# A two-layer graph attention network with a quantised FFN: FFN rebuilt with its own result buffers, and half of the dense stage's second norm finished by ACT and an accumulating DMA

## The chip, the cores and the metric

The kernel runs on one core of a Trainium2 chip. The core has TensorE (PE), VectorE (DVE), ScalarE (ACT) and GpSimd (POOL), each with its own queue of instructions, and SyncE (SP), which here only starts transfers. They wait for each other by semaphores. DMA engines move data between HBM and SBUF, the on-chip memory; PE writes its results to PSUM. The metric is the time of one launch on the device in microseconds (us).

## The reference

Input: 10000 nodes with 768 features, 5000 edges (`src`, `dst`, sorted by `dst`). All norms go over the features of a node.

```
x  = x + GNN(layernorm(x))
x  = x + FFN(layernorm(x))

GNN: for two layers:
       hs, hd = h @ Ws + bs, h @ Wd + bd             (768 x 768, 8 heads of 96)
       e      = leaky_relu(hs[src] + hd[dst]);  logits = e . attn per head
       alpha  = softmax of logits over the edges with the same dst
       h      = layer_norm(elu(sum of alpha * hs[src] per dst) + h) * w + b
     then one more layer_norm with on_w, on_b
FFN: xq = round(clip(x / mean(alpha_a1), -8, 7));  x1 = gelu(xq @ wq1' * scale + b1)    (48 hidden)
     hq = round(clip(clip(x1, -10, 10) / mean(alpha_a2), -8, 7))
     x2 = hq @ wq2' * scale + b2                     (back to 768)
```

A node that receives no edge passes through all the norms of the GNN alone. Half or more of the nodes do.

## The kernel before

`gat_and_quantised_ffn` runs one stage after the other, with a barrier of all engines between two (`end_phase`). A stage is a software pipeline: `pipeline` calls a `body(i)` for i = first ... last, each engine has its own body, and `i.of(-3)` is the tile that began three bodies ago. Most bodies are written out; a stretch in the middle is a hardware loop of eight bodies, from the first multiple of eight above `TAIL` up to 32. The order on an engine is thus the order of the code in its `body`, and semaphores link the engines.

**Prologue** (to 63 us): weights are loaded, rounded and transposed, indices of the edges are sorted out.

**Dense stage** (63 to 587 us, line 520): all nodes, in 40 tiles of 2 x 128 rows (G = 2 halves g of 128 rows). It computes for each node what it would be without edges: layernorm, the norms of the two layers and the outer norm, plus x, and writes `h_table` (after the first norm) and `x_table`. A norm is two DVE instructions per half: (y + minus) * w (L652, L635, L621), where `minus` is the negative mean, then * rstd + b (L656, L639, L626). L656 and L639 also sum up their rows into `total`. ACT sums the rows of X (L697), takes the sums of squares of up to three levels with their accumulator output (L711, six instructions a body) and turns variances into roots by Ln and Exp (L701, L704). DVE makes `var` from the squares (L645) at about the middle of its body, `minus` from the sums (L667) near its end, and `rstd` at its end (L675). ACT's squares wait for `minus`; DVE's next `var` waits for the squares. The last instruction of a tile (L626) adds a PSUM tile pX, in which PE has put X and the outer bias (L600, L602); there is one pX, so PE begins the next only after L626. SP's queue holds, for each body: load X, store to x_table, store to h_table, store the statistics of the first norm.

**Edge layers** (587 to 1239 and 1239 to 1918 us, `edge_layer`): 40 tiles of 127 edges. GpSimd gathers rows of the source (XS) and of the destination (XD) by indirect DMA (L1056), ACT makes a float16 copy of each (XH, L1156), DVE the remainder (L1232), SP's DMA transposes them, PE multiplies by the weights. DVE works out softmax and weights HS (L1254), ACT copies them (VHI, L1165), PE sums per destination, ACT writes the result GA (L1200), DVE adds and norms (U, L1280 to L1342). GA's first row is carried to the next tile by a DMA (L_HS<-L_GA), which L1254 waits for. Only in layer 1 (`final`): two norms, two squares a body on ACT (L1170, L1173); then GpSimd adds x to U by a gathered, accumulating DMA (L1072), waits for it, and scatters U to `x_table` (L1087).

**Last stage, the FFN** (1918 to the end, line 737): again 40 tiles of 2 x 128 rows. SP loads fX from x_table. DVE takes mean and variance (L893, L897, L900), GpSimd makes scale and shift of them in four tiny operations (L799 to L805), ACT applies them (fY, L856), DVE clips and rounds (L904, L907), PE transposes (L821, 12 matmuls), ACT copies out (L864), PE multiplies by w1 (L829, 6 matmuls), ACT does gelu (L871), DVE clips and rounds (L912 to L920), PE multiplies by w2 in three bfloat16 parts (L839, 12 matmuls), ACT copies the result to fOC (L878), GpSimd adds it to fX (L795), SP stores fX.

## Time and profile before

| | us |
|---|---|
| median of 3 runs | 2218.13 (2215.67 to 2222.96) |
| the profiled execution | 2223.58 |
| its span | 2221.8 |
| busy in the span: DVE / PE / ACT / POOL | 1916.2 / 1724.9 / 1250.0 / 857.8 |

The rows come from the one profiled execution. Busy time of an engine says how full it is, not that it sets the end; that is seen where an engine runs without idle time and others wait for it. A releaser in a row (`<-`) is what ended the idle time before an instruction.

### The profile page before, as it was taken

How to read it: one execution, taken by the hardware profiler on the slowest of the kernel's cores; microseconds unless marked ns; L12 is line 12 of the kernel's file. 1: busy time of each engine (PE TensorE's matmuls, PEld its weight loads, DVE VectorE, ACT ScalarE, POOL GpSimd, SP SyncE). 2: the span in 40 equal slices, each digit the busy share in tenths (PEclk: the TensorE clock that was granted, in tenths of full speed). 3: DMA queues.
4: the chain of work that ended last, by engine and by line, in shares of the span. 5: the costliest groups of instructions: out<-in, count | busy, mean ns of one | idle time of the engine just before them, and what ended most of it. 6: DMA issues, size and time to landing. Idle time of an engine off the chain costs nothing. (4 is left out here: it accounts for less than half of the span.)

```text
span 2221.8 us, 31194 instructions
## 1 busy us (share of the span) xinstructions
PE 1724.9 (78%) x8259; PEld 847.5 (38%) x8259; DVE 1916.2 (86%) x3929; ACT 1250.0 (56%) x2962; POOL 857.8 (39%) x874
## 2 busy tenths in 40 slices
PE   0166666666599999999992799989999993189897
PEld 0011111111155555545551354445444551045453
DVE  6599999999569999999996389989899998399996
ACT  3566666665145555555553255655565564277775
POOL 0000000000264555555521224545445543388886
PEclk9998555555599999999996899999999996555655
DMA  5565656552375566656641767978888872446663
GB/s 185 194 200 187 199 188 196 190 189 115 114 163 110 127 137 134 136 124 139 139 98 50 176 104 136 157 131 154 141 157 150 156 141 59 145 185 227 229 233 121
DMA packets 341095, 339.67 MB, mean 153 GB/s; under 512 B 280039, under 2 KB 291216, under 8 KB 340962
## 3 DMA queue, kind: packets, MB, share of 16 engines
q1 hardware_dynamic: 309986, 228.56, 41.5%
q0 software_dynamic: 27520, 100.26, 18.5%
q10 hardware_dynamic: 3456, 9.44, 1.3%
q8 instruction: 40, 0.66, 0.1%
q14 instruction: 93, 0.76, 0.1%
HBM read 161.18 MB, written 123.78 MB: 128 GB/s over the span
## 5 line engine op out<-in xcount | busy, mean ns | idle before, releaser
L1103 PE MATMUL L_pZ<-W,L_hT 128*128 128x384 f16 x5760 | 1005.4, 330 | 0.0
L1103 PEld LDWEIGHTS L_pZ<-W,L_hT 128*128 128x128 f16 x5760 | 542.0, 99 | 397.2 <-issue 71.1
L602 PE MATMUL pX<-X,ident 128*128 128x384 f32 x320 | 260.0, 915 | 0.0
L600 PE MATMUL pX<-bias,pick 15*128 15x384 bf16 x160 | 78.1, 488 | 226.1 <-DVE Y L626 193.5
L1042 POOL MEMSET L_GA<- 1x768 f32 x2 | 1.5, 728 | 593.0 <-POOLq L121 593.0
L1200 ACT ACTIVATE L_GA<-L_pA,L_rs 128x96 f32<-128x96 f32 x720 | 167.8, 348 | 4.8 <-DVE L_rs L1293 4.3
L600 PEld LDWEIGHTS pX<-bias,pick 15*128 15x128 bf16 x160 | 15.7, 98 | 397.4 <-issue 249.6
L1099 PE MATMUL L_pZ<-bias,pick 15*128 15x384 bf16 x320 | 106.0, 331 | 62.7 <-DMA L_hT<-L_XH 62.7
L711 ACT ACTIVATE junk_sq<-Y,minus 128x768 bf16<-128x768 f32 x160 | 147.0, 920 | 6.8 <-DVE minus L667 6.8
L839 PE MATMUL fpO<-w2p,fHQ 65*128 65x384 bf16 x480 | 146.2, 487 | 2.0 <-ACT fOC L878 2.0
L711 ACT ACTIVATE junk_sq<-X,minus 128x768 bf16<-128x768 f32 x80 | 74.1, 927 | 129.9 <-DVE minus L667 129.9
L795 POOL TENSOR_TENSOR fX<-fOC,fX 128x1536 f32<-128x1536 f32 x40 | 137.4, 3435 | 18.8 <-ACT fOC L878 18.2
L1165 ACT ACTIVATE L_VHI<-L_HS 128x776 f16<-128x776 f32 x80 | 68.0, 850 | 131.9 <-DVE L_HS L1254 131.9
L1072 POOL DMA_INDIRECT L_U<-in_x_dram,L_idx_r x40 | 72.3, 1808 | 173.2 <-DVE L_U L1342 169.9
L1087 POOL DMA_INDIRECT h_table<-L_U,L_idx_o x40 | 47.3, 1183 | 212.3 <-DVE L_U L1334 212.3
L1187 ACT ACTIVATE L_vlog<-L_var 128x2 f32<-128x2 f32 x81 | 16.5, 203 | 198.4 <-DVE L_var L1287 198.4
L821 PE MATMUL fpT<-identb,fXQ 128*128 128x128 bf16 x480 | 55.0, 299 | 93.3 <-DVE fXQ L907 93.1
L1182 ACT ACTIVATE L_HS<-L_pZ 128x384 f32<-128x384 f32 x160 | 73.8, 477 | 84.5 <-PE L_pZ L1103 84.4
L893 DVE BATCH_NORM_STATS2 f_stats<-fX 128x6 f32<-128x384 f32 x160 | 77.6, 547 | 39.5 <-DMA fX<-x_table 30.2
L1121 PE MATMUL L_pA<-L_VHI,L_M 128*128 128x388 f16 x160 | 55.3, 346 | 60.0 <-DVE L_VLO L1268 60.0
L1156 ACT ACTIVATE L_XH<-L_XS 128x768 f16<-128x768 f32 x80 | 67.0, 838 | 61.2 <-DMA L_XS<-h_table,L_idx_s 24.2
L602 PEld LDWEIGHTS pX<-X,ident 128*128 128x128 f32 x320 | 79.1, 306 | 52.1 <-issue 52.1
(199 smaller groups left out, 3792.4 us busy)
## 6 DMA issues: line engine op xcount, KB each, us to landing
X<-in_x_dram SPq DMA_DIRECT2D x39, 768.0 KB, 6.6
h_table<-Y SPq DMA_DIRECT2D x39, 768.0 KB, 4.0
x_table<-Y SPq DMA_DIRECT2D x39, 768.0 KB, 4.7
fX<-x_table SPq DMA_DIRECT2D x39, 768.0 KB, 4.3
out_dram<-fX SPq DMA_DIRECT2D x39, 768.0 KB, 3.3
L_KR<-tile_rows SPq DMA_DIRECT2D x80, 64.0 KB, 3.2
L_hT<-L_XH SPq DMA_TRANSPOSE x320
stage<-in_L_gnn_Wsrc_dram ACTq DMA_DIRECT2D x12, 384.0 KB, 4.7
```

The lines of the kernel that those rows point to most:

```text
L600: eng.matmul(pX[:, g, h, 0:HALF], pick[:, 2 * L, :], bias[:, h * HALF:(h + 1) * HALF], start=True, stop=False)
L602: op = eng.matmul(pX[:, g, h, 0:HALF], ident[:, :], X[c][:, g, h * HALF:(h + 1) * HALF], start=False, stop=True)
L711: op = eng.activation(junk_sq[:, 2 * level + g, :], rows_in[b.slot(8)][:, g, :], ACT.Square, bias=minus[:, q, level, g:g + 1], accum_out=s ...
L795: eng.tensor_tensor(xb[:, :, :], OC[b.slot(2)][:, :, :], xb[:, :, :], ALU.add).then_inc(s_fin, 1)
L839: op = eng.matmul(pO[:, g, h, 0:HALF], HQ[q][:, g * P:(g + 1) * P], w2p[:, part, h * HALF:(h + 1) * HALF], start=part == 0, stop=part == 2)
L893: op = eng.bn_stats(stats[:, q, g, h, :], X[c][:, g, h * HALF:(h + 1) * HALF])
L1072: eng.indirect_dma_start(U[c][:, :], None, x_in, bass.IndirectOffsetOnAxis(ap=idx_r[:, c:c + 1], axis=0), bounds_check=N - 1, oob_is_err=F ...
L1099: eng.matmul(pZ[:, h, 0:HALF], pick[:, 2 * layer + side, :], bias[:, h * HALF:(h + 1) * HALF], start=start, stop=False, skip_group_check=True)
L1103: op = eng.matmul(pZ[:, h, 0:HALF], hT[side][part][slot][:, c, :], W[side][wpart][:, c, h * HALF:(h + 1) * HALF], start=False, stop=c == K ...
L1165: eng.activation(VHI[t.slot(2)][:, :], HS[t.slot(4)][:, :], ACT.Copy).then_inc(s_vhi, 1)
L1182: eng.activation(HS[t.slot(4)][:, h * HALF:(h + 1) * HALF], pZ[:, h, 0:HALF], ACT.Copy, scale=Z_SCALE).then_inc(s_hscopy, 1)
L1200: op = eng.activation(GA[q][:, a:z], pA[:, bank, a - bank * VH:z - bank * VH], ACT.Copy, scale=rs[:, q, h:h + 1])
```

## The change

- Dense stage: the second norm's product with rstd is left to ACT for half g = 0 (`activation` with `scale`, which also sums the row), and the bias norm_b[1] is added by an accumulating DMA from GpSimd's queue; `mean_b` corrects the mean for the bias. L626 now also sums its row. Two more squares a body on ACT (level MF, of the finished row) and three tiny copies make mean and 1/deviation of the FFN's norm for each node, and SP stores them in a new `ffn_table`. The third norm starts one body later; TAIL goes from 6 to 9.
- Edge layer 1: the same for rows that got an edge: ACT sums U after the gathered add (L1250 of the new kernel), takes a third square, two tiny copies make `so`, and GpSimd scatters `so` to ffn_table two bodies later. DVE waits for the squares ahead of its first U instruction. TAIL goes from 7 to 9.
- Last stage: ACT takes shift and scale from ffn_table (loaded as FS beside X), so DVE's statistics and GpSimd's four operations go. DVE adds PSUM and fX into own buffers fO. The hidden layer is written twice (112 rows), so that two parts of w2 and the three parts of its bias lie in one matrix w2a: 8 output matmuls a tile instead of 12. One of four clipping operations goes.
- Prologue: loads for the second copy of the hidden rows, and six DMAs that build w2a and w2b.

```diff
...
+                for rows_to, rows_from in ([(w2a[0:F, :], w2p[0:F, 0, :]), (w2a[64:FF, :], w2p[0:F, 1, :]),
+                                            (w2b[:, :], w2p[0:F, 2, :])] +
+                                           [(w2a[FF + j:FF + j + 1, :], w2p[64:65, j, :]) for j in range(3)]):
+                    eng.dma_start(rows_to, rows_from).then_inc(s_bplace, 16)
...
+                    if (b := i.of(-4)).inside(NB):
+                        c = b.slot(8)
+                        wait_apart(eng, s_passed, (s_n2, b.n + 1))
+                        eng.dma_start(Y[c][:, 0, :], norm_b[1][:, :], accum_op=ALU.add).then_inc(s_plusb[c], 16)
...
-                    if (b := i.of(-5)).inside(NB):
+                    if (b := i.of(-6)).inside(NB):
...
+                                y[:, g, :].rearrange("p (h d) -> p h d", h=2), rstd[:, p, G + M2 * G + g:G + M2 * G + g + 1],
+                                pX[:, g, :, 0:HALF], ALU.mult, ALU.add, accum_out=total[:, q, MF, g:g + 1])
...
+                        eng.wait_ge(s_c2, 2 * b.n + 2)
+                        eng.scalar_tensor_tensor(y[:, 1, :], y[:, 1, :], rstd[:, p, 2 * G + 1:2 * G + 2], norm_b[1][:, :],
+                                                 ALU.mult, ALU.add, accum_out=total[:, p, M2, 1:2]).then_inc(s_y2, 1)
...
-                    eng.tensor_scalar(minus[:, q, :, :], total[:, q, :, :], -1.0 / D, None, ALU.mult).then_inc(s_minus, 1)
+                    if (b := i.of(-7)).inside(NB):
+                        eng.wait_ge(s_x1, b.n + 1)
+                    if (b := i.of(-9)).inside(NB):
+                        eng.wait_ge(s_ffn, b.n + 1)
+                    eng.tensor_scalar(minus[:, q, 0:M2, :], total[:, q, 0:M2, :], -1.0 / D, None, ALU.mult).then_inc(
+                        s_minus, 1)
+                    eng.scalar_tensor_tensor(minus[:, q, M2, :], total[:, q, M2, :], -1.0 / D, mean_b[:, :], ALU.mult,
+                                             ALU.add).then_inc(s_minus, 1)
...
+                        eng.activation(y[:, 0, :], y[:, 0, :], ACT.Copy, scale=rstd[:, 1 - q, 2 * G:2 * G + 1],
+                                       accum_out=total[:, 1 - q, M2, 0:1]).then_inc(s_n2, 1)
+                    eng.wait_ge(s_minus, 2 * n + 2)
                     op = None
-                    for level, b in ((0, i), (1, i.of(-2)), (2, i.of(-4))):
+                    for level, b in ((MX, i), (M1, i.of(-2)), (MF, i.of(-7)), (M2, i.of(-5))):
                         if b.inside(NB):
-                            rows_in = X if level == 0 else Y
+                            rows_in = X if level == MX else Y
+                            if level == M2:
...
                         op.then_inc(s_sq, 1)
+                    if (b := i.of(-8)).inside(NB):
+                        eng.wait_ge(s_new, n + 5)
+                        wait(eng, s_fout[b.slot(2)], b.turn(2) * 16)
+                        op = eng.activation(ffn_stat[:, b.slot(2), :, 1], rstd[:, q, G + MF * G:2 * G + MF * G], ACT.Copy,
+                                            scale=step1[:, 1:2])
+                        op.then_inc(s_fr, 1)
+                        eng.wait_ge(s_fr, b.n + 1)
+                        for g in range(G):
+                            op = eng.activation(ffn_stat[:, b.slot(2), g, 0:1], minus[:, 1 - q, MF, g:g + 1], ACT.Copy,
+                                                scale=ffn_stat[:, b.slot(2), g, 1:2])
...
+            if (t := i.of(-8)).inside(ET) and final:
+                c = t.slot(4)
+                wait_apart(eng, s_passed, (s_so, t.n + 1))
+                eng.indirect_dma_start(ffn_table, bass.IndirectOffsetOnAxis(ap=idx_o[:, c:c + 1], axis=0), so[:, c, :],
+                                       None, bounds_check=N - 1, oob_is_err=False).then_inc(s_soput[c], 16)
...
                 op.then_inc(s_sq, 1)
+            if final and (t := i.of(-8)).inside(ET):
+                c = t.slot(4)
+                eng.wait_ge(s_new, t.n + 4)
+                wait(eng, s_soput[c], t.turn(4) * 16)
+                eng.activation(so[:, c, 1:2], rstd[:, p, 2:3], ACT.Copy, scale=inv_step).then_inc(s_sr, 1)
+                eng.wait_ge(s_sr, t.n + 1)
+                eng.activation(so[:, c, 0:1], minus[:, q, 2:3], ACT.Copy, scale=so[:, c, 1:2]).then_inc(s_so, 1)
...
                 eng.activation(root[:, q, :], vlog[:, q, :], ACT.Exp, scale=-0.5).then_inc(s_root, 1)
+            if final and (t := i.of(-6)).inside(ET):
+                eng.wait_ge(s_xr[t.slot(4)], t.turn(4) * 16 + 16)
+                eng.activation(junk_sum[:, :], U[t.slot(4)][:, :], ACT.Copy, accum_out=total[:, q, 2:3]).then_inc(
+                    s_xsum, 1)
...
+                if final and roots_due(i):
+                    eng.wait_ge(s_sq, i.of(-4).n + 1)
...
+                if final and (b := i.of(-6)).inside(ET):
+                    eng.wait_ge(s_xsum, b.n + 1)
+                if final and (b := i.of(-8)).inside(ET):
+                    eng.wait_ge(s_so, b.n + 1)
...
+                        eng.dma_start(FS[c][0:n, :, :].rearrange("p g d -> p (g d)"),
+                                      node_rows(ffn_table, b)).then_inc(s_x[c], 16)
...
-                                for part in range(3):
-                                    op = eng.matmul(pO[:, g, h, 0:HALF], HQ[q][:, g * P:(g + 1) * P],
-                                                    w2p[:, part, h * HALF:(h + 1) * HALF], start=part == 0,
-                                                    stop=part == 2)
+                                eng.matmul(pO[:, g, h, 0:HALF], HQ[q][0:FF + 3, g * P:(g + 1) * P],
+                                           w2a[:, h * HALF:(h + 1) * HALF], start=True, stop=False)
+                                op = eng.matmul(pO[:, g, h, 0:HALF], HQ[q][0:F, g * P:(g + 1) * P],
+                                                w2b[:, h * HALF:(h + 1) * HALF], start=False, stop=True)
...
+                    if (b := i.of(-5)).inside(NB):
+                        xb = X[b.slot(8)]
+                        eng.wait_ge(s_o, b.n + 1)
+                        wait(eng, s_out[b.slot(4)], b.turn(4) * 16)
...
+                            op = eng.tensor_tensor(O[b.slot(4)][:, g, :].rearrange("p (h d) -> p h d", h=2), pO[:, g, :, 0:HALF],
+                                                   xb[:, g, :].rearrange("p (h d) -> p h d", h=2), ALU.add)
+                        op.then_inc(s_fin, 1)
...
```

How the order changes, at three places.

ACT, one body in the middle of the dense stage, before:

```order
L697 ACTIVATE junk_sum,total<-X6 128x2x384 x2
L701 ACTIVATE vlog<-var 128x8
L704 ACTIVATE root<-vlog 128x8
L711 ACTIVATE junk_sq,square<-X6,minus 128x768 x2
L711 ACTIVATE junk_sq,square<-Y4,minus 128x768 x2
L711 ACTIVATE junk_sq,square<-Y2,minus 128x768 x2
L692 ACTIVATE stat<-minus 128x2
L693 ACTIVATE stat<-rstd 128x2
```

and with the change (Y4 is the half g = 0 of the tile four bodies back):

```order
L748 ACTIVATE junk_sum,total<-X0 128x2x384 x2
L752 ACTIVATE vlog<-var 128x10
L755 ACTIVATE root<-vlog 128x10
L760 ACTIVATE Y4,total<-Y4,rstd 128x768
L771 ACTIVATE junk_sq,square<-X0,minus 128x768 x2
L771 ACTIVATE junk_sq,square<-Y6,minus 128x768 x2
L771 ACTIVATE junk_sq,square<-Y1,minus 128x768 x2
L771 ACTIVATE junk_sq,square<-Y3,minus 128x768 x2
L782 ACTIVATE ffn_stat<-rstd,step1 128x2
L787 ACTIVATE ffn_stat<-minus,ffn_stat 128x1 x2
L743 ACTIVATE stat<-minus 128x2
L744 ACTIVATE stat<-rstd 128x2
```

The scaled copy stands between root and the squares, two squares more follow, then the three tiny copies.

ACT, the middle of a body of edge layer 1, before:

```order
L1165 ACTIVATE L1_VHI0<-L1_HS0 128x776
L1170 ACTIVATE L1_junk_sq,L1_square<-L1_U2,L1_minus 128x768
L1173 ACTIVATE L1_junk_sq,L1_square<-L1_U1,L1_minus 128x768
L1156 ACTIVATE L1_XH10<-L1_XD7 128x768
L1182 ACTIVATE L1_HS2<-L1_pZ 128x384 x2
L1187 ACTIVATE L1_vlog<-L1_var 128x2
L1190 ACTIVATE L1_root<-L1_vlog 128x2
L1200 ACTIVATE L1_GA0<-L1_pA,L1_rs 128x96 x4
```

and ACT with the change, at the same place (`so` holds what is scattered to ffn_table):

```order
L1210 ACTIVATE L1_VHI1<-L1_HS3 128x776
L1215 ACTIVATE L1_junk_sq,L1_square<-L1_U1,L1_minus 128x768
L1218 ACTIVATE L1_junk_sq,L1_square<-L1_U0,L1_minus 128x768
L1221 ACTIVATE L1_junk_sq,L1_square<-L1_U2,L1_minus 128x768
L1229 ACTIVATE L1_so<-L1_rstd,step1 128x1
L1231 ACTIVATE L1_so<-L1_minus,L1_so 128x1
L1201 ACTIVATE L1_XH10<-L1_XD2 128x768
L1238 ACTIVATE L1_HS1<-L1_pZ 128x384 x2
L1243 ACTIVATE L1_vlog<-L1_var 128x3
L1246 ACTIVATE L1_root<-L1_vlog 128x3
L1250 ACTIVATE L1_junk_sum,L1_total<-L1_U3 128x768
L1261 ACTIVATE L1_GA1<-L1_pA,L1_rs 128x96 x4
```

The third square and the two copies to `so` moved in ahead of XH1 (the float16 copy of XD), and the row sum ahead of GA.

DVE, one body of the last stage, before:

```order
L893 BN_STATS f_stats<-fX5 128x6 x4
L897 BN_AGGR f_mv<-f_stats 128x2 x2
L900 TENSOR_SCALAR f_var<-f_mv 128x2
L904 TENSOR_SCALAR fY0<-fY0 128x1536
L907 TENSOR_SCALAR fXQ0<-fY0 128x1536
L912 TENSOR_SCALAR fHG0<-fHG0 48x256
L914 TENSOR_SCALAR fHG0<-fHG0,step2 48x256
L917 TENSOR_SCALAR fHG0<-fHG0 48x256
L920 TENSOR_SCALAR fHQ0<-fHG0 48x256
```

and DVE with the change, at the same place:

```order
L930 TENSOR_TENSOR fO0<-fpO,fX0 128x768 x2
L936 TENSOR_SCALAR fY0<-fY0 128x1536
L939 TENSOR_SCALAR fXQ0<-fY0 128x1536
L945 TENSOR_SCALAR fHG0<-fHG0,step2 112x256
L948 TENSOR_SCALAR fHG0<-fHG0 112x256
L951 TENSOR_SCALAR fHQ0<-fHG0 112x256
```

The statistics are gone from its head; the add of the tile five bodies back stands there instead.

## Rows read from the trace of the kernel before

**Rows 1.** busy by stage: length, PE, PEld, DVE, ACT, POOL, clock, DMA, GB/s.

```profile
63.00:587.00 524.00, 318.86 (x480) 94.75 (x480) 484.18 (x914) 317.05 (x812) 0.00 (x0) 0.65 0.55 180
...
1239.00:1918.00 679.00, 579.50 (x3271) 305.36 (x3269) 579.10 (x1202) 364.11 (x959) 295.81 (x305) 0.93 0.73 132
1918.00:2221.80 303.80, 250.82 (x1200) 138.18 (x1200) 252.87 (x520) 210.95 (x281) 237.38 (x205) 0.56 0.54 203
```

**Rows 2.** timeline, DVE, dense stage: start, us, engine, line, operation, [idle <-releaser].

```profile
106.29 0.17 DVE L645 TENSOR_SCALAR var<-square 128x2 f32<-128x2 f32 x1 [1.36 <-ACT junk_sq L711]
...
110.29 0.17 DVE L667 TENSOR_SCALAR minus<-total 128x6 f32<-128x6 f32 x1
...
122.41 0.17 DVE L667 TENSOR_SCALAR minus<-total 128x6 f32<-128x6 f32 x1
```

**Rows 3.** timeline of DVE, a body of edge layer 1.

```profile
1543.53 0.96 DVE L1254 TENSOR_TENSOR L_HS<-L_HS 128x768 f32<-128x768 f32 x1
...
1548.75 0.95 DVE L1232 SCALAR_TENSOR_TENSOR L_XH<-L_XD,L_XH 128x768 f16<-128x768 f32 x1
...
1558.45 0.96 DVE L1254 TENSOR_TENSOR L_HS<-L_HS 128x768 f32<-128x768 f32 x1
```

**Rows 4.** timeline of PE, a body of the last stage.

```profile
2025.28 1.46 PE L821 MATMUL fpT<-identb,fXQ 128*128 128x128 bf16 x12 [0.43 <-DVE fXQ L907]
...
2028.07 4.02 PE L839 MATMUL fpO<-w2p,fHQ 65*128 65x384 bf16 x12
2032.20 1.46 PE L821 MATMUL fpT<-identb,fXQ 128*128 128x128 bf16 x12
```

**Rows 5.** busy time in 50 us of the last stage.

```profile
2000.00:2050.00 50.00, 48.92 (x216) 26.10 (x215) 45.30 (x96) 38.03 (x52) 42.96 (x36) 0.50 0.62 227
```

**Rows 6.** timeline of ACT, dense stage.

```profile
100.64 0.93 ACT L711 ACTIVATE junk_sq<-X,minus 128x768 bf16<-128x768 f32 x1 [2.45 <-DVE minus L667]
...
110.49 0.94 ACT L711 ACTIVATE junk_sq<-X,minus 128x768 bf16<-128x768 f32 x1 [2.06 <-DVE minus L667]
```

**Rows 7.** timeline of DVE, end of the dense stage.

```profile
574.20 1.94 DVE L626 SCALAR_TENSOR_TENSOR Y<-Y,rstd,pX 128x768 f32<-128x768 f32 x2 [1.30 <-PE pX L602]
...
584.39 1.94 DVE L626 SCALAR_TENSOR_TENSOR Y<-Y,rstd,pX 128x768 f32<-128x768 f32 x2 [5.05 <-PE pX L602]
```

**Rows 8.** DMA issues: destination, source, count, KB each, median us to landing.

```profile
stat_table<-stat SPq DMA_DIRECT2D x39, 2.0 KB, 4.0
```

**Rows 9.** timeline of POOL, edge layer 1.

```profile
1544.02 1.94 POOL L1072 DMA_INDIRECT L_U<-in_x_dram,L_idx_r  x1 [7.08 <-DVE L_U L1342]
...
1551.22 1.25 POOL L1087 DMA_INDIRECT x_table<-L_U,L_idx_o  x1 [1.48 <-DMA L_U<-in_x_dram,L_idx_r]
```

**Rows 10.** groups, last stage: xcount | busy us, mean ns | idle.

```profile
L893 DVE BATCH_NORM_STATS2 f_stats<-fX 128x6 f32<-128x384 f32 x160 | 77.6, 547 | 39.5 <-DMA fX<-x_table 30.2 <-DVE fHQ L920 9.3
L900 DVE TENSOR_SCALAR f_var<-f_mv 128x2 f32<-128x2 f32 x40 | 41.0, 1024 | 1.4
...
L795 POOL TENSOR_TENSOR fX<-fOC,fX 128x1536 f32<-128x1536 f32 x40 | 137.4, 3435 | 18.8 <-ACT fOC L878 18.2 <-issue 0.4
```

**Rows 11.** timeline of ACT, a body of edge layer 1.

```profile
1544.52 0.85 ACT L1165 ACTIVATE L_VHI<-L_HS 128x776 f16<-128x776 f32 x1 [0.79 <-DVE L_HS L1254]
...
1547.12 0.83 ACT L1156 ACTIVATE L_XH<-L_XD 128x768 f16<-128x768 f32 x1
...
1552.03 1.17 ACT L1200 ACTIVATE L_GA<-L_pA,L_rs 128x96 f32<-128x96 f32 x5
```

**Rows 12.** waits of DVE in edge layer 1: us in total, times, longest.

```profile
DVE L_HS L1254 <- DMA L_HS<-L_GA: 14.7, 8, 3.2
...
DVE L_HS L1247 <- issue: 7.4, 2, 4.4
```

**Rows 13.** timeline of POOL, end of edge layer 1.

```profile
1900.00 1.05 POOL L1087 DMA_INDIRECT x_table<-L_U,L_idx_o  x1 [4.82 <-DMA L_U<-in_x_dram,L_idx_r]
...
1909.00 1.04 POOL L1087 DMA_INDIRECT x_table<-L_U,L_idx_o  x1 [5.06 <-DMA L_U<-in_x_dram,L_idx_r]
```

284 lines of the change are left out of this document (138 added, 146 removed).

## The prediction

> **What bounds the kernel now.** I read the table by stage first, then the timeline of the busiest engine in one repeated body of each stage, then the waits. The reader should see in [rows 1] that the three stages which the change touches take 524 + 679 + 304 = 1507 of the 2221.8 us, and that each has its own limit. In the dense stage (63 to 587 us) DVE is busy 484 of 524 us. In edge layer 1 (1239 to 1918 us) PE and DVE are each busy 579 of 679 us. In the last stage (1918 to the end) PE is busy 251 and DVE 253 of 304 us, with GpSimd at 237, and TensorE's granted clock is 0.56, so mostly the 1.2 GHz level.
>
> Dense: two successive minus instructions stand 122.41 - 110.29 = 12.12 us apart [rows 2]. That body has no idle time on DVE, so DVE sets the pace. One row earlier shows the other limit, which the change will meet: var at 106.29 waited 1.36 us for ACT's squares. Edge layer 1: one body takes 1558.45 - 1543.53 = 14.92 us on DVE without a gap [rows 3]. Last stage: one body of PE runs from 2025.28 to 2032.20, 6.92 us back to back, and PE is busy 48.9 of 50 us at a clock of 0.50 [rows 4, 5]. There PE is the bound.
>
> **Dense stage.** DVE loses the second-norm product of tile half g=0. One costs 0.93 us: four of them and some small instructions fill the 4.00 us from var to minus [rows 2]. It gains one tiny minus, about 0.08. DVE alone would need 12.12 - 0.93 + 0.08 = 11.27 us. ACT gains the scaled copy (at most one square, 0.94), two squares for the FFN's statistics, and three tiny copies (about 0.45). ACT does its squares between minus and the next var, and DVE's var waits for them, so a loop over both engines exists: six squares took 106.29 - 100.64 = 5.65 us [rows 2, 6], eight take 7.53; var to minus takes 4.00 [rows 2]; minus to the first square takes 0.20 [rows 2, 6] plus 0.08. Sum 11.8 us. This is above 11.27, so ACT and DVE together take over as the bound and the gain is 0.3 us a body, not 0.85. The copy and the tiny ones lie between squares and minus, where ACT idled 2.06 us [rows 6]; they need 1.4, so they are covered with 0.6 to spare. If that cover is gone, each us more costs 40 us.
>
> Over about 33 full bodies this is -11 us. The third norm starts a body later, so bodies 4 to 7 are lighter; I put -5. The end is longer: there each last product waits for PE's copy of X into pX, and two of them stand 584.39 - 574.20 = 10.19 us apart [rows 7]. Tile 39 now needs one more such round, then squares, root, statistics and a small store (a 2 KB one lands in 4.0 us [rows 8]), together some +14 us. Dense: **-2 us**. The accumulating DMA is issued by GpSimd and has from the copy to the squares of the next body, about 18 us, less its wait; an indirect accumulate of the same 384 KB in layer 1 is waited for until 1551.22; its input was ready before DVE's product at 1543.53 and the issue began at 1544.02, so it lands in some 8 us [rows 3, 9]. It is hidden by 10 us. SP's queue now also waits for the FFN statistics at each body's end, and the X load stands behind that; it is issued two bodies ahead, so this is covered.
>
> A rule of the Trainium skill speaks against this part. The row shows a DVE instruction on 128x2 elements taking 1024 ns on average while GpSimd's add runs beside it [rows 10]. GPSIMD Engine Reference, section "Key points", says GpSimd shares its SBUF interfaces with VectorE and contends with instructions that read two SBUF inputs, which is what the dense stage's DVE products are. By that rule GpSimd's new DMA issues would cost DVE time here, and the stage would get longer instead of 2 us shorter; its mechanism and price are the slower rival's below.
>
> **Edge layer 0** changes in nothing that is on the path: 0 us.
>
> **Edge layer 1.** ACT's order changes (second excerpt of the order, above). VHI starts at 1544.52, 0.99 after DVE's product; two squares follow and the XH copy starts at 1547.12, so VHI plus squares took 2.60 [rows 11]. DVE wants that copy at 1548.75, 5.22 after its product [rows 3]. With a third square (0.92) and two tiny copies (about 0.34) ahead of it, the copy starts at 0.99 + 2.60 + 1.26 = 4.85 and ends 0.83 later, at 5.68. DVE then waits about 0.5 us in each of 31 bodies: +15 us. The DVE stall runs in series with everything else of the body, so nothing hides it.
>
> The row sum on ACT (at most 0.92) goes ahead of GA. ACT itself has the time, but GA's first row goes by DMA to the next tile, and DVE waited for that in 8 bodies, 14.7 us in all [rows 12]. These waits grow by about 0.7 each and some new ones appear: +5. The row sum also waits for GpSimd's gathered add to land: 7.7 after DVE's product [rows 3, 9], against a need at 8.5 + 0.5 = 9.0 [rows 3, 11]. It fits with 1.3 to spare. The new wait on the squares ahead of u is met by 1 us or more. GpSimd's extra scatter fits in its idle time in full bodies. With TAIL 9 the hardware loop of eight bodies runs two turns instead of three, so one of two jumps back goes; at two places DVE stood 7.4 us together without a releaser [rows 12], which I take for these: -4. At the end GpSimd alone sets the pace, 9.0 us a tile [rows 13]: gathered add, wait about 5, scatter. The extra scatter adds about 1.1 to each of five: +5. Then tile 39's sum, square, root, and statistics follow before the last scatter, +5. Layer 1: 15 + 5 - 4 + 10 = **+26 us**.
>
> **Last stage.** PE: 12 transposes and six hidden-layer products take 2028.07 - 2025.28 = 2.79 us; the 12 output products take 4.13 to the next body [rows 4]. Eight of them take 2.75, so PE needs 5.54 us a body at the same clock. DVE: its 253 us are 6.3 a body; out go the statistics (77.6 / 40 = 1.94), the var instruction stretched by GpSimd (1.02) and about 0.7 of small work (an estimate) [rows 1, 10]; in come two adds from PSUM. The nearest row is the product with a PSUM operand, 1.94 for two [rows 7]. DVE needs 4.6 to 4.8. GpSimd has nothing left, its 3.4 us add [rows 10] is gone. PE stays the bound: 5.54, a little less where the clock is briefly high; I take 5.45. DMA must move 1.57 MB in that time, 288 GB/s against 203 now at a share of 0.54 [rows 1], so a share of 0.77: enough. Filling and draining now take 303.8 - 39 x 6.92 = 34 us together; of this about 12 go with the statistics, GpSimd's chain of tiny operations behind them and its slow last add (an estimate). Stage: 39 x 5.45 + 22 = 235 us against 303.8: **-69 us**.
>
> Here, too, a rule is weighed. PE was busy 98% of 50 us, yet the clock stayed at 0.50 [rows 5]. The Trainium skill (TensorE: Matmul & The Clock Gate, "What's actually happening") says the throttled state is the default and activity releases it. By the row the stage takes 235 us; by the rule PE is out of the way and DVE's 4.8 gives 209.
>
> The first stage gets two more small loads in SP's queue ahead of the edge lists and some memsets; no row prices them alone, 0 to 2 us, I take +1.
>
> **Sum.** -2 + 26 - 69 + 1 = -44. The profiled execution took 2223.6 us; it lies 5.5 above the median of the runs, 2218.1. 2223.6 - 44 = 2179.6, and on the scale of the median **2174 us**.
>
> **Rivals.**
> *The clock rises in the last stage.* The array is used wider (112 rows or columns instead of 48 and 65). Then PE needs half and DVE's 4.8 is the bound: 39 x 0.65 = -25, so 2149 us. Against it stands the full PE at 0.50 in [rows 5]; the mean of 0.56 shows that it does rise at times. Chance 0.17.
> *Layer 1 turns into a chain over ACT.* If the gathered add lands 1.3 us later, ACT waits, GA, its DMA and DVE's next product all slip, and the row sum itself is on the path: +0.9 us x 31 = +28, so 2202 us. For it: the margin is small and DMA is busiest here, 0.73 [rows 1]. Chance 0.13.
> *The last stage is bound by transfers or hand-offs.* If 203 GB/s rises only to 250, a body takes 6.3 us: +33, 2207 us. Against it: 0.54 of the DMA time moves 203. Chance 0.08.
> *Slower than before.* GpSimd's DMA issues stop DVE in the dense stage, up to 1.94 us a tile as the longest issue in [rows 9] takes: 40 x 1.94 = +78, so 2252 us. It decides from 1.1 us a tile (44 / 40). Against it: in [rows 3, 9] DVE's product keeps 0.96 us beside such an issue. Chance 0.03.
>
> **How the numbers follow.** Forecast 0.59 with 2158 to 2192. The range 2142 to 2208 takes in the first rival and most of the second. About 0.3% can be told from no change here, 2211 to 2225: faster 0.95, same 0.02, slower 0.03.
>
> **What would show it.** Dense: minus to minus 11.8 us, DVE waiting for ACT's squares in each body, the last rounds 10.2. Layer 1: DVE's XH(XD) product waiting for ACT about 0.5 us in each body, period 15.4; a longer end on GpSimd. Last stage: PE without gaps, 5.5 us a body, clock near 0.5. A clock near 1 there, ACT waiting for the gathered add in layer 1, or DVE instructions of the dense stage above 1.01 us would make the prediction wrong.

## The result, and the profile after

The changed kernel took **2140.05 us** (median of 4 runs, 2128.70 to 2144.89), the kernel before, on the same chip, 2219.91 us (4 runs, 2215.67 to 2222.96). The ratio is 0.9634, with a 95% interval of 0.9592 to 0.9676: 80 us faster, where I forecast 44 and a range that ended at 2142. The profiled run is the fastest of the four, 2128.70 us with a span of 2126.6, so its trace lies some 11 us under the median; I use it for what happens inside a body, and take stage lengths from other runs too. Two launches below stand apart from the others of their kernel, at a lower granted clock, and have no part in a ratio: the profiled one of f12n_dve (2290.19 us against 2200.56 to 2204.40) and one of dnosq (5324.52 us).

Busy time by stage after the change (columns as in [rows 1], which they answer to; the second row is edge layer 0):

```profile
63.00:578.80 515.80, 310.61 (x480) 92.88 (x480) 462.32 (x986) 451.75 (x1178) 34.22 (x40) 0.56 0.70 213
578.80:1201.60 622.80, 567.92 (x3280) 303.91 (x3280) 552.25 (x1163) 335.04 (x880) 308.36 (x327) 0.96 0.61 126
1201.60:1921.60 720.00, 583.50 (x3280) 305.51 (x3280) 586.93 (x1218) 452.00 (x1206) 331.51 (x367) 0.92 0.69 132
1921.60:2126.60 205.00, 157.03 (x1040) 88.99 (x1040) 177.86 (x280) 153.48 (x201) 0.56 (x2) 0.88 0.84 301
```

The last row holds the surprise: 205.0 us against 303.2 (before, from its first load at 1918.6), with a granted clock of 0.88 where it was 0.56. The cuts between edge layers are not drawn at the same event in the two traces, so I count both layers together:

| stretch | forecast | two traces | in seven runs below that change only the last stage |
|---|---|---|---|
| first stage and dense, up to edge layer 0 | -1 | 589.7 to 578.8: -10.9 | end at 583.1 to 584.3 in six: about -6; at 579.7 in f12w_dve |
| both edge layers | +26 | 1328.9 to 1342.8: +13.9 | 1341 to 1347: +12 to +18 |
| last stage | -69 | 303.2 to 205.0: -98.2 | (changed there) |

The seven are those of the last stage without f12n_dve and b8out. The sum of the two traces is -95.2; the medians differ by 80.

PE in the last stage, after (timeline, two bodies; answers to [rows 4]):

```profile
2026.12 0.84 PE L865 MATMUL fpT<-identb,fXQ 128*128 128x128 bf16 x12
2026.80 0.82 PE L873 MATMUL fpH<-fXT,w1T 128*112 128x256 bf16 x6
2028.19 0.32 PE L882 MATMUL fpO<-w2a,fHQ 115*128 115x384 bf16 x1 [0.57 <-DVE fO L930]
2028.45 0.33 PE L884 MATMUL fpO<-w2b,fHQ 48*128 48x384 bf16 x1
...
2030.32 0.84 PE L865 MATMUL fpT<-identb,fXQ 128*128 128x128 bf16 x12
```

The 12 transposes took 1.46 us before and take 0.84 now: PE runs at its 2.4 GHz level, and it waits for DVE's add into fO. DVE in the same stretch (timeline):

```profile
2026.22 1.82 DVE L930 TENSOR_TENSOR fO<-fpO,fX 128x768 f32<-128x768 f32 x2
2027.96 0.95 DVE L936 TENSOR_SCALAR fY<-fY 128x1536 f32<-128x1536 f32 x1
2028.95 0.96 DVE L939 TENSOR_SCALAR fXQ<-fY 128x1536 bf16<-128x1536 f32 x1
2029.82 0.35 DVE L945 TENSOR_SCALAR fHG<-fHG,step 112x256 f32<-112x256 f32 x1
2030.20 0.30 DVE L948 TENSOR_SCALAR fHG<-fHG 112x256 f32<-112x256 f32 x1
2030.54 0.29 DVE L951 TENSOR_SCALAR fHQ<-fHG 112x256 bf16<-112x256 f32 x1
```

From 2026.22 to 2030.83 these rows leave no gap, and in 23 of the 39 steps of the stage, where the next add follows at once, a body is 4.51 us; the body shown is one of the longer ones, with 0.32 us of idle time behind it. DVE sets the pace. The window that answers to [rows 5], where PE was busy 48.92 of 50 us at 0.50:

```profile
2000.00:2050.00 50.00, 43.62 (x284) 25.13 (x285) 48.05 (x77) 41.18 (x55) 0.00 (x0) 0.90 0.97 338
```

The dense stage, DVE, one full body (timeline; answers to [rows 2]):

```profile
302.68 0.17 DVE L688 TENSOR_SCALAR var<-square 128x2 f32<-128x2 f32 x1 [0.26 <-ACT junk_sq L771]
...
306.68 0.17 DVE L715 TENSOR_SCALAR minus<-total 128x6 f32<-128x6 f32 x1
306.76 0.15 DVE L717 SCALAR_TENSOR_TENSOR minus<-total,mean_b 128x2 f32<-128x2 f32 x1
```

and ACT there: eight squares from 295.19 to 302.56, 7.37 us, then the next eight at 306.95 (timeline; answers to [rows 6]):

```profile
295.19 0.94 ACT L771 ACTIVATE junk_sq<-X,minus 128x768 bf16<-128x768 f32 x1 [0.50 <-DVE minus L717]
...
302.56 0.28 ACT L782 ACTIVATE ffn_stat<-rstd,step 128x2 f32<-128x2 f32 x1
...
306.95 0.94 ACT L771 ACTIVATE junk_sq<-X,minus 128x768 bf16<-128x768 f32 x1 [0.50 <-DVE minus L717]
```

306.95 - 295.19 = 11.76 us, and var waits 0.26 us for the squares: the loop over ACT and DVE that the forecast put at 11.8.

Waits of DVE in the full bodies of edge layer 1 (us in total, times, longest; answers to [rows 12]):

```profile
DVE L_XH L1293 <- ACT L_XH L1201: 17.9, 31, 0.6
DVE L_HS L1315 <- DMA L_HS<-L_GA: 9.3, 13, 1.9
DVE L_HS L1308 <- issue: 3.1, 1, 3.1
```

### The profile page after: what moved, and what is told of

Read it like the earlier page. It is cut to its first block and busy times, and to the rows that moved or that the text cites. A ratio compares the mean times of both kernels' runs of the same rounds, so it can differ in the third digit from the quotient of the medians.

```text
span 2126.6 us, 31000 instructions
## 1 busy us (share of the span) xinstructions
PE 1622.0 (76%) x8099; PEld 793.2 (37%) x8099; DVE 1822.1 (86%) x3729; ACT 1414.3 (67%) x3493; POOL 679.6 (32%) x755
## 5 line engine op out<-in xcount | busy, mean ns | idle before, releaser
L642 PE MATMUL pX<-X,ident 128*128 128x384 f32 x320 | 253.4, 893 | 0.0
L771 ACT ACTIVATE junk_sq<-Y,minus 128x768 bf16<-128x768 f32 x240 | 220.5, 920 | 4.8 <-DVE minus L717 4.8
L623 POOL DMA_DIRECT2D Y<-norm_b x40 | 34.2, 856 | 509.9 <-ACT Y L760 509.9
L640 PEld LDWEIGHTS pX<-bias,pick 15*128 15x128 bf16 x160 | 15.6, 98 | 386.6 <-issue 283.2
L1243 ACT ACTIVATE L_vlog<-L_var 128x3 f32<-128x3 f32 (+1 forms) x83 | 16.9, 203 | 187.1 <-DVE L_var L1350 187.1
L900 ACT ACTIVATE fY<-fX,fS 128x768 f32<-128x768 f32 x80 | 77.9, 1021 | 31.4 <-DVE fXQ L939 26.5
L865 PE MATMUL fpT<-identb,fXQ 128*128 128x128 bf16 x480 | 39.0, 239 | 72.9 <-DVE fXQ L939 69.0
L1293 DVE SCALAR_TENSOR_TENSOR L_XH<-L_XD,L_XH 128x768 f16<-128x768 f32 x80 | 76.3, 954 | 21.0 <-ACT L_XH L1201 20.9
L1144 PEld LDWEIGHTS L_pZ<-bias,pick 15*128 15x128 bf16 x320 | 33.3, 104 | 153.5 <-issue 136.9
L1293 DVE SCALAR_TENSOR_TENSOR L_XH<-L_XS,L_XH 128x768 f16<-128x768 f32 x80 | 76.1, 951 | 16.1 <-ACT L_XH L1201 16.1
```

The costliest lines, as they stand in the source:

```text
L640: eng.matmul(pX[:, g, h, 0:HALF], pick[:, 2 * L, :], bias[:, h * HALF:(h + 1) * HALF], start=True, stop=False)
L642: op = eng.matmul(pX[:, g, h, 0:HALF], ident[:, :], X[c][:, g, h * HALF:(h + 1) * HALF], start=False, stop=True)
L771: op = eng.activation(junk_sq[:, 2 * level + g, :], rows_in[b.slot(8)][:, g, :], ACT.Square, bias=minus[:, q, level, g:g + 1], accum_out=s ...
L900: op = eng.activation(Y[q][:, g, :], X[c][:, g, :], ACT.Identity, bias=FS[c][:, g, 0:1], scale=FS[c][:, g, 1:2])
L1144: eng.matmul(pZ[:, h, 0:HALF], pick[:, 2 * layer + side, :], bias[:, h * HALF:(h + 1) * HALF], start=start, stop=False, skip_group_check=True)
L1293: eng.scalar_tensor_tensor(XH[side][1][:, :], rows_in[:, :], H_SCALE, XH[side][0][:, :], ALU.mult, ALU.subtract).then_inc(s_lo[side], 1)
```

## The experiments

My theory after the trace was that the wider array (112 and 115 rows or columns instead of 48 and 65) had raised the clock, as my first rival had it. The first three runs take that apart, a fourth asks what bounds the stage now.

**f12narrow**: the last stage's matmuls as they were before (48 hidden rows, w2 in three parts, without the six prologue DMAs that build w2a and w2b), all else of the change kept.

```diff
-eng.matmul(pO[:, g, h, 0:HALF], HQ[q][0:FF + 3, ...], w2a[...], start=True, stop=False)
-op = eng.matmul(pO[:, g, h, 0:HALF], HQ[q][0:F, ...], w2b[...], start=False, stop=True)
+for part in range(3):
+    op = eng.matmul(pO[:, g, h, 0:HALF], HQ[q][0:65, ...], w2p[:, part, ...], ...)
```

> The changed kernel with the last stage's matmuls back in the form of before: 48 hidden columns, and 12 output matmuls over 65 rows of HQ; everything else of the change stays. It computes the same. Theory A (the wider array raised the clock): with narrow matmuls TensorE's granted clock in the last stage falls back to about 0.5, PE needs its 6.92 us a body again and is the bound; the stage takes 39 x (6.92 - 4.58) = 91 us longer than in the changed kernel, total 2140 + 91 = 2231 us. Rival B (the clock rose because something else left the stage: GpSimd's work, or DVE's statistics beside it, or PE now has gaps): the clock stays at 0.84 to 1, PE's 12 matmuls fit, and the time stays within 15 us of 2140.

Measured 2134.72 us (ratio to before 0.9633, interval 0.9611 to 0.9655), no slower than the changed kernel. The last stage lasts 206.2 us, a body 4.48. Busy time in 50 us of it, and PE there:

```profile
2040.00:2090.00 50.00, 41.98 (x331) 27.75 (x330) 48.56 (x78) 41.68 (x55) 0.00 (x0) 0.93 0.97 344
```

```profile
2029.02 2.11 PE L879 MATMUL fpO<-w2p,fHQ 65*128 65x384 bf16 x12 [0.94 <-DVE fO L926]
2030.97 0.83 PE L861 MATMUL fpT<-identb,fXQ 128*128 128x128 bf16 x12
```

The same 30 matmuls that filled PE's body at a clock of 0.50 before now stand at 0.93 with a wait of 0.94 in each body. Theory A falls: the repacked matmuls are not what shortened the stage. At the 2.4 GHz level they did not even save PE time: 12 narrow output products take 1.95 us from the first start to the next transpose, the change's 8 take 2.13 (4 x 0.53).

**f8narrow**: narrow, with `range(2)` in place of `range(3)`, so w2's third part is left out.

> As the run before, narrow (48 columns, 65 rows), but with 8 output matmuls instead of 12: the third part of w2 is left out, so the result is not the reference's. It has as many matmul columns as the changed kernel, over fewer rows. Theory A (width raises the clock): clock about 0.5, PE 5.45 to 5.54 us a body as I forecast for the change, stage 39 x (5.5 - 4.58) = 36 us longer, total 2176 us. Rival B (something else raises it): clock 0.84 to 1, 4.5 us a body, 2140 us.

Measured 2134.79 us (ratio 0.9619, 0.9601 to 0.9638), stage 207.7 us. The clock was lower than in f12narrow although PE had less to do, and the time the same:

```profile
2040.00:2090.00 50.00, 44.75 (x272) 27.18 (x271) 46.63 (x75) 40.56 (x53) 0.00 (x0) 0.68 0.96 332
```

So fewer matmuls did not raise the clock either. The edit leaves out a part of w2.

**f12wide**: the changed kernel with the 115-row product issued twice.

```diff
+for again in range(2):
+    eng.matmul(pO[...], HQ[q][0:FF + 3, ...], w2a[...], start=again == 0, stop=False)
```

> The changed kernel with 12 output matmuls: the one over 115 rows is issued twice, so two parts of w2 are counted twice and the result is not the reference's. Theory A (width raises the clock): the clock stays high; an output matmul took 0.265 us there, so PE needs 4 x 0.265 = 1.06 us more on its 3.6, about 4.7, against DVE's 4.51: 4.6 to 4.8 us a body, 0 to 8 us longer in all, 2140 to 2148 us. Rival C (the clock rose since there are fewer matmuls, so that PE has gaps): with 12 PE is full again, the clock falls to 0.5, 6.9 us a body, +91, 2231 us.

Measured 2146.22 us (ratio 0.9683, 0.9663 to 0.9703), 4.85 us a body, clock 1.00:

```profile
2040.00:2090.00 50.00, 43.87 (x315) 21.81 (x312) 46.42 (x72) 39.70 (x53) 0.00 (x0) 1.00 0.95 325
```

As theory A has it, and so no evidence for it beside f12narrow: it refutes only rival C. The kernel counts two parts of w2 twice.

**fnoclip**: the changed kernel without DVE's clip of Y (the line of L936 and its wait are deleted).

> The changed kernel without DVE's clip of Y in the last stage (0.95 us a body); the values are not clipped, so the result may differ from the reference's. Theory D (DVE is the bound of the last stage at 4.51 us a body, its four kinds of work back to back): the period falls towards the next limit, ACT's 1.95 + 1.49 + 0.56 = 4.0 us, so -0.5 x 39 = -20 us, 2120 us. Rival E (the transfers are the bound, their share is 0.94 to 1.00): the period stays at 4.5 and the time at 2140.

Measured 2123.68 us (ratio 0.9581, 0.9561 to 0.9601), 4.20 us a body:

```profile
2000.00:2050.00 50.00, 44.04 (x310) 24.88 (x310) 42.01 (x72) 45.18 (x59) 0.00 (x0) 0.97 0.99 368
```

DVE was the bound (theory D), as its time fell with DVE's work. 0.95 us of DVE work bought only 0.31: at 4.2 ACT is busy 90% and the DMA engines 99%, at 368 GB/s. These stand right behind DVE; which of them ends last was not separated.

The next runs put back what had left the stage beside the matmuls, and price the matmuls alone.

**f12n_dve**: f12narrow with the four statistics instructions on X back on DVE, unused.

```diff
+for g in range(G):
+    for h in range(2):
+        op = eng.bn_stats(fstats[:, q, g, h, :], X[c][:, g, h * HALF:(h + 1) * HALF])
```

> The narrow kernel with 12 output matmuls once more (PE's work as before), and DVE gets the four statistics instructions on X back in each body of the last stage (1.94 us; their result is not used, the output is the reference's). Run f12narrow showed clock 0.9 to 1 and 4.48 us a body with the same work of PE that had a clock of 0.50 and 6.92 us before, so width did not raise the clock. Theory F (the clock holds while the other engines hand PE its next work fast enough, and DVE's pace of 6.3 us a body before was too slow for that): with DVE at 4.48 + 1.94 = 6.42 us the clock falls back to 0.5 to 0.6 and PE is nearly full again, 6.7 to 6.9 us a body; 2135 + 39 x 2.35 = 2227 us. Rival G (it was GpSimd's work beside, or its chain of small operations, that kept the clock low): the clock stays at 0.8 or more, DVE alone is the bound at 6.4 us a body; 2135 + 39 x 1.94 = 2211 us.

Measured 2203.30 us (ratio 0.9928, 0.9908 to 0.9949). In its trace the last stage lasts 280.4 us, with 6.33 us in most bodies. The clock in it compares poorly with the other traces: where PE is at its high level, 12 transposes take 0.93 us here instead of 0.83.

```profile
2100.00:2200.00 100.00, 88.92 (x457) 53.05 (x458) 96.78 (x169) 58.96 (x77) 0.00 (x0) 0.60 0.72 240
```

Both theories miss a half: with GpSimd idle PE's transposes ran at the 1.2 GHz level in 31 of 40 bodies (mean clock 0.60), as F said; but PE did not bind, DVE's 6.33 did, as G said.

**f12n_pool**: f12narrow with a GpSimd add of X to X in each body.

```diff
+eng.tensor_tensor(PJ[:, :, :], X[c][:, :, :], X[c][:, :, :], ALU.add).then_inc(s_pj, 1)
```

> The narrow kernel with 12 output matmuls, and GpSimd adds X to X into a buffer of its own in each body (3.4 us, like its add before; not used, the output is the reference's). Theory F (pace of DVE decides the clock): DVE is stretched only while it shares with GpSimd; the clock stays at 0.8 or more; 4.5 to 5.0 us a body, 2135 to 2155 us. Rival G (GpSimd's work kept the clock low): clock 0.5 to 0.6, PE full, 6.9 us a body, 2228 us.

Measured 2219.71 us (ratio 1.0005, 0.9989 to 1.0021): the whole gain of the change is gone with one unused add a body. I had reasoned about the clock and missed this price. Timeline of DVE, then of POOL, in the same stretch:

```profile
2000.97 3.39 DVE L945 TENSOR_SCALAR fXQ<-fY 128x1536 bf16<-128x1536 f32 x1
...
2006.91 0.94 DVE L942 TENSOR_SCALAR fY<-fY 128x1536 f32<-128x1536 f32 x1
2007.88 3.39 DVE L945 TENSOR_SCALAR fXQ<-fY 128x1536 bf16<-128x1536 f32 x1
```

```profile
2000.13 3.41 POOL L857 TENSOR_TENSOR fPJ<-fX 128x1536 f32<-128x1536 f32 x1 [3.51 <-DMA fS<-ffn_table]
2007.03 3.42 POOL L857 TENSOR_TENSOR fPJ<-fX 128x1536 f32<-128x1536 f32 x1 [3.49 <-DMA fS<-ffn_table]
```

The rounding into fXQ takes 0.96 us alone and 3.39 here. The add ends at 2003.54, and 2003.54 + 0.82 is where fXQ ends (2004.36): DVE's instruction stood still until GpSimd's was over. Two such roundings stand 6.91 us apart; a hold of this size meets the rounding in 19 of 40 bodies and in others the clip of Y. The Trainium skill (SBUF — State Buffer, section "Who interferes with whom") says that tensor_scalar in a mode that uses both port pairs and a GpSimd instruction exclude each other, and that the later one blocks fully; the trace agrees, with 2.4 us lost in each such body. PE at 0.50 needs about the same time, so this run does not say what the clock alone would have cost, and not what GpSimd's add cost in the kernel before, where it met another instruction (b8out).

**b8out**: the kernel *before*, with 8 output products (`range(2)`), third part left out.

> The kernel before, with one edit: 8 output matmuls a body instead of 12 (the third part of w2 is left out, so the result is not the reference's). It prices what I called the whole gain of the last stage, fewer matmuls, alone. By my forecast's way of counting (PE full at 1.2 GHz, 6.92 - 1.38 = 5.54 us, then DVE at 6.3 is the bound) a body takes 6.3 to 6.4 us: -39 x 0.55 = -21 us, 2198 us, clock still near 0.5. Rival (the clock rises once there are fewer matmuls): DVE is the bound all the same, 6.3, also 2198, but with a clock of 0.8 or more. If both fail and the time stays at 2218, transfers or the hand-offs over GpSimd are the bound.

Measured 2211.59 us (ratio 0.9975, 0.9958 to 0.9992), 7 us faster where both theories said 20: a body takes 6.64 us. DVE in this run, and GpSimd beside it (timelines):

```profile
2040.48 1.94 DVE L893 BATCH_NORM_STATS2 f_stats<-fX 128x6 f32<-128x384 f32 x4 [0.22 <-DVE fHQ L920]
...
2042.89 0.95 DVE L900 TENSOR_SCALAR f_var<-f_mv 128x2 f32<-128x2 f32 x1
2043.75 0.94 DVE L904 TENSOR_SCALAR fY<-fY 128x1536 f32<-128x1536 f32 x1
```

```profile
2040.37 3.44 POOL L795 TENSOR_TENSOR fX<-fOC,fX 128x1536 f32<-128x1536 f32 x1
2044.04 1.69 POOL L799 TENSOR_TENSOR f_r<-f_var,f_power 128x2 f32<-128x2 f32 x1 [0.23 <-DVE f_var L900]
...
2046.84 0.21 POOL L805 TENSOR_SCALAR f_nm<-f_nm 128x2 f32<-128x2 f32 x1 [0.20 <-POOL f_nm L803]
2047.01 3.43 POOL L795 TENSOR_TENSOR fX<-fOC,fX 128x1536 f32<-128x1536 f32 x1
```

f_var, 128x2, is held from 2042.89 to 2043.84; the add ends at 2043.81. GpSimd's queue is a closed round: the add (3.44 us), f_var as soon as the add is over, the four tiny operations, and the next add at once. It needs 6.64 us, and in 26 of 28 full bodies the next add starts with no wait. PE waits 1.10 us a body for DVE, and DVE is stretched to GpSimd's pace by the hold: in all 28 bodies f_var ends 0.02 to 0.04 us after the add, however early it began. With the 0.17 us that an instruction of this size takes in [rows 2], DVE's body would be about 5.9 us (an estimate: 6.64 - 0.95 + 0.17). So GpSimd, with DVE's held f_var inside its round, stood right beside PE all along, and PE's saved matmuls were worth almost nothing by themselves. It is the third outcome that the expectation names, the hand-offs over GpSimd; no run takes GpSimd's work alone out of the kernel before.

**f12n_dve1**: as f12n_dve with two of the four instructions (`for h in range(1)`).

> As f12n_dve (narrow, 12 output matmuls), with half of the added statistics: two instructions, 0.97 us a body on DVE, so DVE needs 4.48 + 0.97 = 5.45 us. PE needs 6.92 us at 1.2 GHz. In f12n_dve the period was DVE's 6.33 at a clock of 0.5 to 0.7. Theory H (the clock takes the level that the other engines' pace asks for, and PE does not bind at its low level): 5.45 us a body, clock between 0.65 and 0.85, 2135 + 39 x 0.97 = 2173 us. Rival (there are two stable states, and below some pace PE sits at 1.2 GHz and binds): stretches of bodies at 6.92 us with the clock at 0.50, 2190 to 2228 us.

Measured 2192.11 us (ratio 0.9862, 0.9830 to 0.9894), at the lower end of the rival's range. PE (timeline):

```profile
2034.48 2.94 PE L880 MATMUL fpO<-w2p,fHQ 65*128 65x384 bf16 x12 [1.75 <-DVE fO L935]
2037.21 1.49 PE L862 MATMUL fpT<-identb,fXQ 128*128 128x128 bf16 x12
2038.63 1.48 PE L870 MATMUL fpH<-fXT,w1T 128*48 128x256 bf16 x6
2040.04 4.02 PE L880 MATMUL fpO<-w2p,fHQ 65*128 65x384 bf16 x12
2043.86 1.49 PE L862 MATMUL fpT<-identb,fXQ 128*128 128x128 bf16 x12
...
2054.99 0.83 PE L862 MATMUL fpT<-identb,fXQ 128*128 128x128 bf16 x12
...
2058.21 2.14 PE L880 MATMUL fpO<-w2p,fHQ 65*128 65x384 bf16 x10 [1.62 <-DVE fO L935]
```

PE goes back and forth. At the high level it waits for DVE in a body (1.75 and 1.62 us in these rows), and a body takes 5.4; then the clock falls in the midst of the products at 2034.48, PE becomes full at 1.2 GHz (2037.21 to 2043.86, 6.65 us a body) and binds, for two bodies here and for up to six elsewhere in the stage; then the clock rises and PE waits again. So PE does bind at its low level where DVE's pace lies between its two times, and 6.65 is PE's real body there. In f12n_dve the pace of 6.33 is so near to 6.65 that the low level costs only 0.3 us a body.

**f12w_dve**: f12wide with the four statistics instructions on DVE.

> f12wide (12 output matmuls, 8 of them over 115 rows and 112 hidden columns; result not the reference's since one matmul is issued twice) with the same four statistics instructions on DVE as in f12n_dve. DVE needs about 6.35 us a body. Theory H (pace sets the clock, width does not): clock 0.5 to 0.7 as in f12n_dve, and DVE's 6.33 us a body, 2200 to 2212 us. Rival (a wider array does keep the clock up at the same pace of the others, which f8narrow's 0.66 to 0.83 against the changed kernel's 0.83 to 1.00 speaks for): clock 0.8 or more, and the same period, since DVE is the bound; the time does not tell them apart, the clock does.

Measured 2207.49 us (ratio 0.9939, 0.9914 to 0.9964), 6.35 us in most bodies:

```profile
2000.00:2100.00 100.00, 82.35 (x450) 38.96 (x450) 95.99 (x168) 59.84 (x78) 0.00 (x0) 0.78 0.71 244
```

0.78 against 0.60 in f12n_dve, at the same pace and count, which points the rival's way, though it fell a little short of 0.8. It is not shown that width does it: the trace of f12n_dve has the slower high level named there, and the wider products also keep PE busy longer (at the high level 2.8 us for the 12, from 2002.01 to 2004.79, against 1.95 in f12narrow). Where DVE is the bound the higher clock buys nothing. The kernel counts two parts of w2 twice.

The dense stage and edge layer 1:

**dy2dve**: the dense stage's split undone; DVE makes both second-norm products.

```diff
-eng.scalar_tensor_tensor(y[:, 1, :], ..., accum_out=total[:, p, M2, 1:2]).then_inc(s_y2, 1)
+for g in range(G):
+    op = eng.scalar_tensor_tensor(y[:, g, :], ..., accum_out=total[:, p, M2, g:g + 1])
...
-eng.activation(y[:, 0, :], y[:, 0, :], ACT.Copy, scale=rstd[...], ...).then_inc(s_n2, 1)
-eng.dma_start(Y[c][:, 0, :], norm_b[1][:, :], accum_op=ALU.add).then_inc(s_plusb[c], 16)
```

> The changed kernel with one part undone: in the dense stage DVE makes both second-norm products again (0.93 us more a tile), ACT's scaled copy and the accumulating DMA are gone. Same result. The product stands ahead of var, beside ACT's squares. My theory (dense is a loop of 8 squares on ACT and 4.0 us on DVE, 11.76 us, with DVE's own work 0.26 us below it): DVE's own work becomes the bound at 11.50 + 0.93 = 12.43 us, +0.67 x 36 = +24 us, 2164 us. Rival (the accumulating DMA and its issue on GpSimd cost DVE or the transfers as much as the product saves): 2135 to 2145 us.

Measured 2160.29 us (ratio 0.9722, 0.9701 to 0.9743), a body 12.22 us. The split is worth 20 us, where I had expected 24; 0.46 us in each of some 36 bodies is 17 of them, and one body of 15.1 us at a turn of the hardware loop, in which ACT stands without a releaser, makes up the rest in the trace.

**dnosq**: `(MF, i.of(-7))` taken out of the list of squares.

> The changed kernel without ACT's two squares for the FFN's statistics in the dense stage (the statistics of nodes that no edge updates are then wrong, and so is the result for them). My theory (var waits for the squares, and 8 of them set 11.76 us a body): with 6 squares the loop needs 9.9 us and DVE's own work of 11.27 (my sum) to 11.50 (period less the waits seen) is the bound: -0.26 to -0.49 us a body, -9 to -18 us, 2122 to 2131 us, and DVE no longer waits for ACT. Rival (DVE is the bound already, and the waits seen are slack of its queue): 2138 to 2142 us.

Measured 2132.90 us (ratio 0.9593, 0.9569 to 0.9617), 11.41 us in most bodies. -7 us, a little short of the 9 to 18 that I expected: two squares cost 0.35 us a body, DVE's own work is 11.41, where I had counted 11.27, and one body of 15.6 us at a turn of the loop gives some 4 us back.

**l1nothird**: edge layer 1 without row sum, third square, small copies and scatter, and with the tail of seven bodies as before. The FFN then reads stale statistics.

> The changed kernel without the FFN's statistics in edge layer 1: no row sum, third square, small copies and scatter, and the tail of seven bodies as before; the last stage reads stale statistics for updated nodes, so the result is not the reference's. By my forecast's terms this layer got 26 us longer: 2140 - 26 = 2114 us; by the distance between the two traces (first minus of the layer to the first load of the last stage: 629.1 before, 649.9 after) it got 21 us longer: 2119 us. Of this 17 us is what the order of ACT cost (run l1late), so if that is most of it, 2117 to 2121.

Measured 2120.17 us (ratio 0.9537, 0.9513 to 0.9561): these cost 20 us.

**l1late**: in edge layer 1 ACT's third square and small copies go behind the XH(XD) copy.

```diff
+if (t := i.of(1)).inside(ET):
+    high(1, t)
 if final and (t := i.of(-7)).inside(ET):
-    op = eng.activation(junk_sq[:, 2, :], ...)
-op.then_inc(s_sq, 1)
+    eng.activation(junk_sq[:, 2, :], ...).then_inc(s_sq, 1)
 if final and (t := i.of(-8)).inside(ET):
     ...
-if (t := i.of(1)).inside(ET):
-    high(1, t)
```

> The changed kernel with ACT's order in edge layer 1 altered: the third square and the two small copies for the FFN's statistics stand behind the XH(XD) copy instead of ahead of it. Same result. My theory (the third square and the copies delay the XH copy, and DVE waits 0.5 to 0.6 us for it in each full body, in series with all else): the wait goes, the period falls from 15.6 to about 15.0, 31 x 0.57 = -18 us, 2140 - 18 = 2122 us. Rival (the wait only moves: DVE then waits for the third square ahead of U, or PE's and ACT's next copies slip by the same 1.3 us): 2135 to 2145 us.

Measured 2122.89 us (ratio 0.9576, 0.9550 to 0.9603): -17 us, the time of my theory. The interval just touches the changed kernel's, 0.9592 to 0.9676, but the next run has the same order and comes out the same. The waits of DVE (us in total, times, longest), with no row for XH any more:

```profile
DVE L_HS L1318 <- DMA L_HS<-L_GA: 14.3, 14, 2.3
```

This kernel computes all that the changed kernel does and is faster than both kernels of the case.

**l1late2**: l1late, with the row sum moved from ahead of GA to behind EX.

> Run l1late with one step more: ACT's row sum stands behind GA and EX instead of ahead of GA. Same result. Theory (the row sum delays GA's first row on its way by DMA to the next tile, for which DVE waited 14.3 us in 14 bodies of l1late): these waits shrink by up to 0.9 each, -5 to -12 us, 2111 to 2118 us. Rival (these waits come from the transfer's own spread of landing times, which other traffic sets, and the delayed copy of ZC costs as much): 2120 to 2125 us.

Measured 2122.70 us (ratio 0.9559, 0.9533 to 0.9584), the same as l1late: the rival. The waits for the carry did not shrink:

```profile
DVE L_HS L1317 <- DMA L_HS<-L_GA: 20.6, 13, 4.6
```

## Why the prediction was right or wrong

**First stage and dense, -1: too small, about -6.** Its mechanism stood. The period is 11.76 us (11.8 forecast), set by ACT's squares and DVE's 4.0 us; without two squares DVE's own 11.41 binds (dnosq); the lighter early bodies gave their 5 us. The full bodies before were on average 12.25 us long, not the 12.12 that I multiplied with: I had taken the undisturbed body for the mean. With 11.83 on average now, that is 3 of the missing 5 us; the first stage cost none of the +1 that I gave it (first minus at 73.8 and 73.2). The end came as computed in most runs: 38.5 us before (551.3 to 589.7, from the minus of the last full body), 52.9 in f12narrow (531.0 to 583.9), +14. In the trace of the changed kernel it is 47.8, because TensorE's granted clock from 530 to 550 us was 0.76 there and 0.50 in f12narrow, so the copies into pX were ready earlier and the last rounds took 8.4, 6.0 and 8.3 us instead of 10.2, 7.4 and 10.1. That is the whole step from -6 to the trace's -11, and f12w_dve (0.74) shows it again.

**The accumulating DMA is hidden, and GpSimd's issues stop nobody.** The *slower* rival did not happen: the 32 large DVE products that ran beside one of those issues averaged 1012 to 1018 ns, their like without one 1013. The 40 second-norm products left on DVE never met an issue; they average 1019 ns.

**Edge layer 0, 0.** Two bodies at loop turns were 15.2 and 15.4 us long instead of 17.0 and 17.3, the full bodies 14.2 in both; that makes up most of the 4 us by which the layer is shorter. It is no scatter: b8out has 17.0 and 17.1 again, and the other traces of the changed code 15.1 to 16.1 (f12n_dve aside). What in the change does it is open.

**Edge layer 1, +26: measured +21** (first minus to the first load of the last stage: 629.1 before, 649.9 after), and +20 by l1nothird. The wait for the XH copy came as computed: 17.9 us in 31 bodies against 15. The end came as computed: 68.5 to 78.7 us, +10. The loop turns gave 7.4 - 3.1 = 4.3 (-4). One term had the wrong sign: the carry waits, put at +5, fell from 14.7 to 9.3. I had added the row sum's length to them, but in a body that waits for ACT anyway DVE reaches the carry later; l1late took the first wait away and the second rose to 14.3. l1late2 shows that the row sum ahead of GA was not what they hang on. The rival of a chain over ACT did not happen in the full bodies: from 1290 to 1850 us ACT has no wait for the gathered add. It has one at each of the last four tiles, 18.2 us in all, where GpSimd sets the pace.

**Last stage, -69: measured -98.** The step that failed reads "PE stays the bound: 5.54, a little less where the clock is briefly high; I take 5.45". DVE was the bound, at 4.51, which its own term, 4.6 to 4.8, had nearly right. Three readings were at fault.

First, I took the granted clock of 0.50 in [rows 5] as a property of the stage's matmuls and carried it over. f12narrow has the very same matmuls at 0.93. In the runs with these 30 matmuls the clock went with the pace at which the others gave PE its next work: at 4.48 us a body it held, at 5.4 it went back and forth, at 6.33 it was 0.60 (f12n_dve). The pace alone does not give it: f8narrow had 0.68, with most bodies of 4.5 to 4.7 us.

Second, I read 6.92 us of PE as "back to back". In [rows 4] both runs of transposes start right after DVE's rounding, and in all 30 full bodies of that trace they start 0.06 to 0.14 us behind it; PE's own body at 1.2 GHz is 6.65 (f12n_dve1). PE was nearly full, and still waited for DVE in each body.

Third, I gave GpSimd no pace. Timelines of GpSimd and DVE in the kernel before:

```profile
2026.73 3.44 POOL L795 TENSOR_TENSOR fX<-fOC,fX 128x1536 f32<-128x1536 f32 x1 [0.22 <-issue]
2033.80 3.44 POOL L795 TENSOR_TENSOR fX<-fOC,fX 128x1536 f32<-128x1536 f32 x1 [0.28 <-ACT fOC L878]
```

```profile
2029.49 0.70 DVE L900 TENSOR_SCALAR f_var<-f_mv 128x2 f32<-128x2 f32 x1
...
2031.18 0.96 DVE L907 TENSOR_SCALAR fXQ<-fY 128x1536 bf16<-128x1536 f32 x1
```

The add ends at 2030.17, the held f_var at 2030.19, and so in each full body, whether f_var took 0.70 or 1.48 us; the tiny operations follow, then the next add, at once in 15 of 28 bodies and after up to 0.5 us for fOC in the others. My 6.3 for DVE had that hold in it, 1024 ns in [rows 10], but I took it for a cost of DVE and not for the mark of GpSimd's round of 6.64 us. With GpSimd's 6.64 beside PE's 6.65, and each handing work to the other, neither was "the" bound: taking matmuls alone gave 7 us (b8out), putting DVE's statistics back into the changed stage took 69 away again (f12n_dve against f12narrow), a GpSimd add 85, through its hold on DVE's rounding (f12n_pool). The gain came from what left DVE and GpSimd; the forecast laid it on PE. How it divides between these two was not measured. Filling and draining, which I put at 22 us, took 28 (205.0 - 39 x 4.54).

The rule of the Trainium skill that I weighed (TensorE: Matmul & The Clock Gate, "What's actually happening", activity releases the throttle) pointed to 209 us for this stage; 205.0 were measured, so the trace agrees in time; but the row that spoke against the rule stands as well, as the clock stayed at 0.50 in f12n_dve1 from 2001 to 2021 us with PE busy 20.00 of 20 us. The first rival gave 2149 by the same calculation, at a chance of 0.17. Its time was nearer (9 us off instead of 34), but the reason I gave it, the width of the array, is refuted as the cause: f12narrow, without the width, is as fast. Whether width has a smaller part in the clock stays open (f12w_dve).

The rival of transfers: no. They went from 203 to 301 GB/s, and 368 in fnoclip, so 338 in the full bodies was not their limit.

**Left open.** Why PE at 1.2 GHz, busy in 98% of the time, stays there for 50 us in [rows 5], and in other stretches rises after one or two bodies (f12n_dve1), was not settled; no run changed only that. At 4.2 us a body (fnoclip) ACT or the transfers end last; which, is open.

## What to carry to other kernels

A full engine at a low granted clock is not yet the bound: ask what pace the others could keep if it were twice as fast, by their chain and not their busy time, and treat both as bounds that move together. A tiny instruction with a long duration that always ends with another engine's is not a cost of its own engine: it shows whose pace both keep. Before crediting an edit with the whole gain of a stage, price its parts alone: here the matmul repacking was worth nothing, and work taken off DVE and GpSimd worth 97 us (303.2 against f12narrow's 206.2). In an engine's queue the place of a small new instruction matters more than its length: the same three instructions cost 17 us ahead of the copy that DVE waits for, and about 3 us behind it together with the row sum, the scatter and the longer tail (l1late against l1nothird, which has none of these), with launches of one kernel up to 20 us apart.

## What the runs showed of the hardware that I had not expected

- A GpSimd add over 128x1536 held a one-input DVE tensor_scalar until it ended: 3.39 us instead of 0.96 (f12n_pool), and 0.95 us for a 128x2 one (b8out). DVE's adds with one PSUM operand were not held: in f12n_pool 25 of them ran beside GpSimd's add and took 936 to 958 ns each, the 55 others 936 to 960.
- At the high level, products over changing rows stood 0.265 us apart (48 and 115 rows in turn), those that keep their rows 0.162 to 0.163 (12 narrow ones from 2029.02 to 2030.97), for the same 384 columns. f12wide has both in one kernel: 0.17 us from a product over 115 rows to the next over 115, 0.26 where the rows change. Timeline of PE's weight loads in the changed kernel: each load stands alone, after an idle time, and is not run ahead.

```profile
2028.16 0.10 PEld L882 LDWEIGHTS fpO<-w2a,fHQ 115*128 115x128 bf16 x1 [0.79 <-issue]
2028.44 0.09 PEld L884 LDWEIGHTS fpO<-w2b,fHQ 48*128 48x128 bf16 x1 [0.18 <-issue]
```

- TensorE can swing between its two levels, with one to six bodies at the low one, in a stage with the same work in each body (f12n_dve1).
